# Four edits to an adaLN block with linear attention and a mixture of experts: prefill queue, gate product, last rows of a group, first group's last pass

## The chip, the cores and the metric

One core of a Trainium2 chip runs the whole program. The metric is the device time of one execution in microseconds (us). The engines are TensorE (PE; PEld are its weight loads), VectorE (DVE), ScalarE (ACT), GpSimd (POOL) and SyncE (SP). Every engine works through its own instructions in order and waits on semaphores. DMAs are issued from SP, ACT and POOL, each into a queue of its own; POOL's are indirect (scatter by a table of row numbers).

## The reference

`x` is 2 x 1024 tokens of 512 channels, f32. With `mod = silu(c) @ wmod` in six rows `sa, ca, ga, sb, cb, gb` (the gates `ga`, `gb` floored at 0.25 in magnitude):

```python
h = layernorm(x) * (1 + ca) + sa
x = x + ga * attention(h)          # linear: q, k = elu(h W) + 1; kv = k^T v per head; out = (q kv) z, then Wo
h = layernorm(x) * (1 + cb) + sb
x = x + gb * ffn(h)                # router on h/|h|: softmax, top 2 of 8 experts, weights to sum 1
# expert e: (h @ Wa[e]) @ Wb[e], 512 -> 128 -> 512
```

## The kernel before, in words

The 2048 tokens are 16 tiles of 128 (NT = 16), 8 per batch (TB = 8). The program is written out by hand, engine by engine, and the order within each engine is fixed by the text of its block.

**Projections and attention.** For each tile DVE normalises (`next_norm`, with POOL taking the inverse root, `inverse_std`, L505 and L507), PE transposes h (L1276) and multiplies it by Wk, Wv and Wq in split precision (`project`, L1291: three passes of four matmuls each). ACT and DVE form the feature maps, and PE adds up k^T v (L1342). When a batch is done, `mask_kv` and `make_m` join kv and Wo to one matrix m (L1375). Wo is multiplied by the gate `ga` first: `gate_wo` (L532), one 128x2048 product on POOL per batch. DVE and PE wait for it only at m, but POOL and DVE run beside it.

**The joint stage, `step(i)`, i = 0 to 16.** Step i finishes tile i (`attention(i)`, L1040 adds it to x, `statistics_2`, `modulate_2` writes the normalised row to `rows` with L1047 and L1051), begins tile i + 1 (`normalise_q`, L1019 to L1029; PE's `transpose_qz`, L1399; ACT's `split_qz`, L745; DVE's `rest_of_qz`, L1035), projects tile i + 9 while there is one, and routes: PE transposes the row (L1416) and computes the logits (`route`, L1426). DVE's `choose(i)` (L1059 on) stands at the head of step i + 1. Then come PE's `positions` (L1434, L1435: how many rows of each expert came before), DVE's `end_rows` and `find_slots` (up to L1094), and POOL's `scatter_rows` (L585), which scatters each token's two rows to their expert's slots in a DRAM buffer `slots`.

**Slots and blocks.** The 16 tiles are two groups of 8 (TG). Each group has room for 1024 rows per expert in `slots`; as not every slot is used, the whole buffer is filled beforehand with finite numbers (the prefill, 32,896 KB from `wa_f`). After a group's last tile PE adds up the counts (`totals`, L1441) and DVE makes the tables (`make_tables`, L1102 to L1139) that say for 23 blocks of 128 slots (BLOCKS) which expert and which rows they hold. For each block SP loads the rows (`load_block`, x_blk, five buffers) and, in the first group, the expert's Wa (`load_wa`); PE transposes (L1448), multiplies by Wa (`block_up`, L1460) and Wb (`block_down`, L1474); ACT copies between (L770, L775); ACT (first group, L783) or DVE (second group, `gate_y`, L1161) weighs the result, and POOL scatters it to the tokens' rows in `parts` (`scatter_block`, L593). `find_rows_to` (L1145) on DVE gives the scatter its row numbers. A load waits until the block five before it was transposed, weighed and given its rows.

**Order around the change.** The first group's blocks are spread over steps 9 to 16, three in each, as slots a, b and c:

```python
SLOT_BATCHES = {9: (None, 0, 1), 10: (2, 3, 4), 11: (5, 6, 7), 12: (8, 9, 10), 13: (11, 12, 13),
                14: (14, 15, 16), 15: (17, 18, 19), 16: (20, 21, 22)}
```

In a step PE does positions(i-1), attention(i), block a, transpose_qz(i+1), block b, transpose_h2(i), totals if a group has ended, block c, route(i). SP's order is load_ahead(a), reload_x(i+1) (the x tile again, since q was written over it; it waits for qz(i+1)), load_ahead(b), load_ahead(c). POOL's is inverse_std_2, scatters of the blocks before a and b, inverse_norm, scatter_rows(i-1), the scatter before c.

The second group's 23 blocks follow as a pass of their own (the second pass, index j). Beside it the first group's tiles are finished: from j = 6 on, every second block, SP loads the two `parts` rows of a tile into one of three buffers (`load_parts`, L440), POOL adds them (`add_parts`, L601), and DVE multiplies by the gate `gb` and adds to x (`finish`, L1168, L1171), both one pair of blocks after the load; SP stores the tile. The second group's tiles are finished after the pass from buffers `last_0` and `last_1`.

**SP's queue early on.** SP issues all loads, then four copies that sort Wa by expert, then the prefill (L384), then Wo again for the second batch (`load_wo(1)`, L359), then `reload_x(0)` (L392) and so on.

## Time and profile before

| | us |
|---|---|
| median of 3 runs | 512.51 |
| lowest, highest | 510.77, 516.79 |
| the profiled execution: its own time | 514.36 |
| its span, first to last instruction | 512.6 |
| busy: PE, DVE, ACT, POOL | 401.4, 324.7, 175.2, 182.7 |
| mean granted clock of TensorE | 0.900 |

All rows come from that one profiled execution. In a timeline a line has start, length, engine, line of the kernel, operation, tiles and count; the bracket gives the engine's idle time before it and what ended it. In the chain of waits a line has start, length and what the end of the program waited for at that time. The granted clock is a share of full speed, 2.4 GHz; its lower level is half of it.

### The profile page before, as it was taken

The numbers are of one execution on the slowest core, as the hardware profiler recorded it, in microseconds if no ns is written. First come the engines' busy times: TensorE is split into PE (matmuls) and PEld (weight loads), VectorE is DVE, ScalarE is ACT, GpSimd is POOL, SyncE is SP. The second block draws the span as 40 slices with busy tenths as digits, with TensorE's granted clock in tenths as the row PEclk, the third lists the DMA queues.
The fourth block names the chain that finished last, engine by engine and source line by source line (L and its number), as shares of the span: only waits on it lengthen the run. The fifth ranks groups of instructions, "written<-read, shape, count | busy, mean of one in ns | idle before, by whom it ended". The sixth has DMA issues, their size and how long they took to land.

```text
span 512.6 us, 7259 instructions
## 1 busy us (share of the span) xinstructions
PE 401.4 (78%) x1984; PEld 311.6 (61%) x1984; DVE 324.7 (63%) x791; ACT 175.2 (34%) x366; POOL 182.7 (36%) x226
## 2 busy tenths in 40 slices
PE   5999998698879999697865788888897497757500
PEld 2677776576678888585644677666675465545200
DVE  6877888956678899874778464656534154354427
ACT  1746562133134332331331342445543132222000
POOL 1215543432225434641222223455444133434310
PEclk9999999799989999988985787999988698898955
DMA  8999999999801111110631776766644457657349
GB/s 294 387 391 362 406 422 420 418 418 419 296 0 63 41 44 62 42 62 22 177 110 47 220 155 182 217 202 219 209 132 173 123 151 246 210 196 254 118 160 352
DMA packets 43380, 107.90 MB, mean 210 GB/s; under 512 B 4810, under 2 KB 8906, under 8 KB 39248
## 3 DMA queue, kind: packets, MB, share of 16 engines
q1 hardware_dynamic: 36016, 88.55, 49.9%
q0 software_dynamic: 6240, 16.82, 9.0%
q10 hardware_dynamic: 1088, 2.10, 1.1%
q8 instruction: 16, 0.26, 0.2%
q14 instruction: 20, 0.16, 0.1%
HBM read 50.66 MB, written 60.46 MB: 217 GB/s over the span
## 4 chain that ended last, share of the span: by engine, by line
PE 37%; DVE 28%; issue 12%; DMA 8%; POOL 7%; ACT 4%; SPq 1%; DVEq 1%; POOLq 0%; ACTq 0%
PE bank L1291 13%; PE bank L1474 5%; PE bank L1460 5%; DMA xq<-x 3%; PE bank L1448 3%; DMA x_blk<-slots 3%; PE bank L1426 2%; DVE h L923 2%; DVE rows L1051 2%; DVE y_blk L1161 2%; DVE rows L1047 2%; POOL part L601 2%; PE bank L1270 1%; PE bank L1375 1%; POOL parts L593 1%
## 5 line engine op out<-in xcount | busy, mean ns | idle before, releaser
L593 POOL DMA_INDIRECT parts<-y_blk,blk_to x46 | 46.0, 1000 | 82.8 <-DVE blk_to L1145 46.7
L1474 PE MATMUL bank<-wb_f,upT_blk 128*128 x92 | 51.2, 639 | 17.1 <-DVE y_blk L1161 16.1
L770 ACT ACTIVATE xT_blk<-bank 128x512 f32<-128x512 f32 x46 | 27.4, 596 | 88.5 <-PE bank L1448 88.5
L1291 PE MATMUL bank<-w_hi,hT_hi 128*128 128x512 f32 x192 | 57.4, 421 | 0.0
L1460 PE MATMUL bank<-xT_blk,wa_blk 128*128 128x128 f32 x368 | 54.5, 297 | 0.0
L1291 PE MATMUL bank<-w_lo,hT_hi 128*128 128x512 f32 x192 | 53.5, 401 | 0.1
L1291 PE MATMUL bank<-w_hi,hT_lo 128*128 128x512 f32 x192 | 52.7, 397 | 0.8 <-DVE hT_lo L928 0.8
L1460 PEld LDWEIGHTS bank<-xT_blk,wa_blk 128*128 128x128 f32 x368 | 50.8, 214 | 0.5 <-issue 0.4
L1448 PEld LDWEIGHTS bank<-ident,x_blk 128*128 128x128 f32 x184 | 24.6, 158 | 33.0 <-issue 16.9
L1448 PE MATMUL bank<-ident,x_blk 128*128 128x128 f32 x184 | 32.2, 304 | 14.6 <-issue 7.0
L1291 PEld LDWEIGHTS bank<-w_hi,hT_lo 128*128 128x128 f32 x192 | 37.0, 193 | 9.4 <-DVE hT_lo L928 1.2
L1291 PEld LDWEIGHTS bank<-w_lo,hT_hi 128*128 128x128 f32 x192 | 37.1, 194 | 8.9 <-DVE w_lo L932 0.5
L1291 PEld LDWEIGHTS bank<-w_hi,hT_hi 128*128 128x128 f32 x192 | 34.0, 192 | 6.4 <-issue 1.4
L585 POOL DMA_INDIRECT slots<-rows,slot x32 | 32.9, 1027 | 8.1 <-issue 6.9
L505 POOL TENSOR_SCALAR var_eps<-mean_var 128x1 f32<-128x1 f32 x16 | 12.6, 786 | 56.8 <-DVE mean_var L907 56.5
L513 POOL TENSOR_SCALAR var_eps<-mean_var 128x1 f32<-128x1 f32 x16 | 3.6, 226 | 78.3 <-DVE mean_var L914 78.3
L526 POOL TENSOR_TENSOR k_acc<-k_acc,k_sb 128x512 f32<-128x512 f32 x14 | 22.2, 1588 | 24.8 <-DVE k_sb L958 24.8
L1040 DVE TENSOR_TENSOR xq<-xq,bank 128x512 f32<-128x512 f32 x16 | 10.9, 683 | 31.6 <-PE bank L1291 26.9
L1161 DVE SCALAR_TENSOR_TENSOR y_blk<-bank,x_blk,mods 128x512 f32<-128x512 f32 x23 | 17.2, 749 | 16.8 <-PE bank L1474 16.8
L923 DVE SCALAR_TENSOR_TENSOR h<-h,rstd,mods 128x512 f32<-128x512 f32 x16 | 22.6, 1412 | 7.9 <-POOL rstd L507 7.7
L1474 PEld LDWEIGHTS bank<-wb_f,upT_blk 128*128 128x128 f32 x92 | 15.0, 205 | 20.1 <-issue 20.1
L660 ACT ACTIVATE hT_hi<-bank 128x256 fp32r<-128x256 f32 x32 | 10.4, 377 | 38.8 <-PE bank L1291 34.8
(160 smaller groups left out, 809.6 us busy)
## 6 DMA issues: line engine op xcount, KB each, us to landing
slots<-wa_f SPq DMA_DIRECT2D x1, 32896.0 KB, 86.4
x_blk<-slots SPq DMA_DIRECT2D x46, 257.0 KB, 3.1
wa_blk<-wa_by SPq DMA_DIRECT2D x23, 256.0 KB, 3.6
xq<-x SPq DMA_DIRECT2D x18, 256.0 KB, 3.4
wmod_raw<-wmod SPq DMA_DIRECT2D x4, 1024.0 KB, 15.1
part<-parts SPq DMA_DIRECT2D x16, 256.0 KB, 4.3
out<-xq SPq DMA_DIRECT2D x16, 256.0 KB, 4.6
wmod_raw<-wmod SPq DMA_DIRECT2D x4, 512.0 KB, 5.4
```

The source lines that it names most:

```text
L505: nc.gpsimd.tensor_scalar(var_eps[:], mean_var[:, 1:2], LN_EPS, None, ALU.add).then_inc(var_ready, 1)
L526: nc.gpsimd.tensor_tensor(k_acc[:], k_acc[:], k_sb[:], ALU.add).then_inc(k_added, 1)
L585: nc.gpsimd.indirect_dma_start(out=slots[:, :], out_offset=bass.IndirectOffsetOnAxis(ap=slot[:, n % 2, k:k + 1], axis=0), in_=rows[:, n % ...
L593: nc.gpsimd.indirect_dma_start(out=parts[:, :], out_offset=bass.IndirectOffsetOnAxis(ap=blk_to[:, s:s + 1], axis=0), in_=y_blk[:, s % YBLK ...
L770: nc.scalar.activation(xT_blk[:, s % 2, :], xT_ps[:], ACT.Copy).then_inc(xT_ready, 1)
L923: nc.vector.scalar_tensor_tensor(out=h[:], in0=h[:], scalar=rstd[:, 0:1], in1=shift, op0=ALU.mult, op1=ALU.add).then_inc(h_ready, 1)
L1040: nc.vector.tensor_tensor(xq[:, n, :], xq[:, n, :], attn_ps[:], ALU.add).then_inc(x1_ready, 1)
L1161: nc.vector.scalar_tensor_tensor(out=y_blk[:, s % YBLK, :], in0=y_ps[:], scalar=x_blk[:, s % XBLK, C + 1:C + 2], in1=mods[:, GB, 1, :], op ...
L1291: last = mm(dst, part[:, cols(k)], w_of(k), start=(part is hi and w_of is w_hi_of and k == 0), stop=(part is passes[2][0] and w_of is pass ...
L1448: last = nc.tensor.transpose(xT_ps[:, cols(k)], x_blk[:, s % XBLK, cols(k)], ident[:])
L1460: last = mm(up_ps[:, cols(0)], wa_blk[:, s % WBLK, cols(k)], xT_blk[:, s % 2, cols(k)], start=(k == 0), stop=(k == KC - 1))
L1474: mm(y_ps[:], upT_blk[:, s % 2, :], wb_f[:, bass.ds(e * C, C)], start=True, stop=True).then_inc(y_mm, 1)
```

## The change

1. **Prefill on ACT's queue.** The fill of `slots` leaves SP. ACT issues it in two halves, one per group, between its tiles 5 and 6, once `wa_f` has landed; the first row scatter of each group waits for its own half.
2. **Gate product on VectorE.** `gate_wo` moves from POOL to DVE: for the first batch after tile 6, for the second at the end of step 5, after `find_slots`.
3. **A group's last rows scattered directly.** In steps 8 and 16 DVE does end_rows, find_slots and make_tables right after choose, and POOL scatters these rows at the head of the step. In step 8 PE counts the group behind attention(8), in step 16 behind block 20. `slot` has three buffers for it. In all steps that project no tile and end no group (7 and 9 to 15), positions(i-1) moves behind attention(i), and transpose_qz (and split_qz on ACT) moves ahead of block a.
4. **First group's last pass loosened, in rows of its own.** The two `parts` rows of all eight tiles have rows of their own, which the second group's last pass then takes over (hence its new waits). The loads move to ACT and begin at j = 4; add comes 3 blocks after the load, finish 5 and store 7.

```diff
-        PARTS_FROM = 6
+        PARTS_FROM = 4
...
+        def part_of(j, lag):
+
+            t = (j - PARTS_FROM - lag) // 2
+            return t if (j - PARTS_FROM - lag) % 2 == 0 and 0 <= t < TG else None
...
-    part_0 = block_row("part_0", PARTS, C)
-    part_1 = block_row("part_1", PARTS, C)
-    last_0 = at("last_0", [P, TG, C], F32, U_AT)
-    last_1 = at("last_1", [P, TG, C], F32, U_AT + TG * ROW)
+    part_0 = at("part_0", [P, TG, C], F32, U_AT)
+    part_1 = at("part_1", [P, TG, C], F32, U_AT + TG * ROW)
...
-            sp.dma_start(slots.rearrange("(p m r) c -> p m (r c)", p=P, r=FILL),
-                         wa_f[:].rearrange("p k n -> p (k n)")[:, 0:FILL * ROWLEN].unsqueeze(1).broadcast_to(
-                             (P, G * E * CAP // P // FILL, FILL * ROWLEN))).then_inc(filled, 16)
...
+            stored = 0
             for j in range(BLOCKS):
                 load_ahead(BLOCKS + j)
-                t = (j - PARTS_FROM) // 2
-                if j >= PARTS_FROM and j % 2 == 0 and t < TG:
-                    load_parts(t)
-                    if t >= 2:
-                        store(t - 2)
-            for t in range(TG - 2, TG):
-                store(t)
+                if part_of(j, 7) is not None:
+                    store(stored)
+                    stored += 1
+            for n in range(stored, TG):
+                store(n)
+            sp.wait_ge(out_ready, TG)
             in_all(sp, blk_out, NBLK)
             for n in range(TG // 2):
-                load_last(sp, n, 0, last_0)
+                load_last(sp, n, 0, part_0)
...
-                        if t == TB - 2:
-                            gate_wo(b)
...
-                if n == 0:
-                    pool.wait_ge(filled, 16)
+                if n % TG == 0:
+                    pool.wait_ge(filled[n // TG], 16)
...
+                if i and i % TG == 0:
+                    scatter_rows(i - 1)
...
-                if i >= 1:
+                if i >= 1 and i % TG:
                     scatter_rows(i - 1)
...
+                if part_of(j, 3) is not None:
+                    add_parts(part_of(j, 3))
...
+            def fill_slots(g):
+
+                fill = 4
+                act.dma_start(slots[g * E * CAP:(g + 1) * E * CAP, :].rearrange("(p m r) c -> p m (r c)", p=P, r=fill),
+                              wa_f[:].rearrange("p k n -> p (k n)")[:, 0:fill * ROWLEN].unsqueeze(1).broadcast_to(
+                                  (P, E * CAP // P // fill, fill * ROWLEN))).then_inc(filled[g], 16)
...
             tile(GA + 1, GA + 1)
+            act.wait_ge(wa_in, 16)
+            for g in range(G):
+                fill_slots(g)
...
+            def load_parts(n):
+
+                if n == 0:
+                    in_all(act, blk_out, BLOCKS)
+                    act.wait_ge(x1_ready, NT)
+                for half, dst in ((0, part_0), (1, part_1)):
+                    act.dma_start(dst[:, n, :], parts_t[:, half * NT + n, :]).then_inc(part_in[n], 16)
...
+                if i + 1 < NT:
+                    split_qz(i + 1)
                 if a is not None:
                     block_slot(a)
-                if i + 1 < NT:
-                    split_qz(i + 1)
...
+                if part_of(j, 0) is not None:
+                    load_parts(part_of(j, 0))
             in_all(act, blk_out, NBLK)
+            act.wait_ge(out_ready, TG)
             for n in range(TG // 2):
-                load_last(act, n, 1, last_1)
+                load_last(act, n, 1, part_1)
...
+            def gate_wo(b):
+
+                dve.wait_ge(wo_in, 16 * (b + 1))
+                dve.wait_ge(gates_ready, 2)
+                nc.vector.tensor_tensor(wo_f[:], wo_f[:], mods[:, GA, b, :].unsqueeze(1).broadcast_to((P, KC, C)),
+                                        ALU.mult).then_inc(wo_gated, 1)
...
             dve.wait_ge(x_in[3], 16)
+            gate_wo(0)
             tile(TB - 1, 1)
...
+                if i and i % TG == 0:
+                    end_rows(i - 1)
+                    find_slots(i - 1)
+                    make_tables(i // TG - 1)
                 if i + 1 < NT:
                     normalise_q(i + 1)
...
-                if i >= 1:
+                if i >= 1 and i % TG:
                     end_rows(i - 1)
                     find_slots(i - 1)
+                if t == NT - 2:
+                    gate_wo(1)
                 if i == TB - 1:
                     rest_of_m(1)
                 if t + 1 < NT:
                     rest_of_hT(t + 1)
                 if c is not None:
                     find_rows_to(c)
-                if i and i % TG == 0:
-                    make_tables(i // TG - 1)
 
...
+                if part_of(j, 5) is not None:
+                    finish(part_of(j, 5))
             gate_y(NBLK - 1)
+            finish(TG - 1)
             for n in range(TG, NT):
...
-                if i >= 1:
+                early = t < NT or i % TG == 0
+                if i >= 1 and early:
                     positions(i - 1)
                 if i < NT:
                     attention(i)
+                if i >= 1 and not early:
+                    positions(i - 1)
+                if i and i < NT and i % TG == 0:
+                    totals(i // TG - 1)
+                if i + 1 < NT:
+                    transpose_qz(i + 1)
                 if a is not None:
                     block_slot(a)
-                if i + 1 < NT:
-                    transpose_qz(i + 1)
+                if i == NT:
+                    totals(i // TG - 1)
```

## Rows read from the trace of the kernel before

**Rows 1.** Chain that ended last on the page: shares by engine.

```profile
PE 37%; DVE 28%; issue 12%; DMA 8%; POOL 7%; ACT 4%; SPq 1%; DVEq 1%; POOLq 0%; ACTq 0%
```

**Rows 2.** Stages: length; PE, PEld, DVE, ACT, POOL busy (count); clock; DMA; GB/s.

```profile
147.70:162.75 15.05, 14.86 (x81) 12.50 (x82) 13.14 (x34) 5.39 (x13) 5.47 (x8) 1.00 0.06 19
...
260.87:276.77 15.90, 8.70 (x34) 7.32 (x34) 11.99 (x48) 2.64 (x6) 5.19 (x8) 0.68 0.25 84
294.03:383.79 89.76, 77.17 (x440) 61.11 (x440) 48.56 (x174) 40.36 (x89) 39.42 (x53) 0.92 0.66 190
383.79:403.40 19.61, 10.06 (x47) 6.82 (x47) 7.61 (x41) 4.92 (x11) 8.95 (x9) 0.82 0.44 146
...
428.17:490.53 62.36, 39.58 (x194) 27.32 (x194) 28.94 (x58) 11.64 (x27) 25.36 (x24) 0.87 0.55 186
```

**Rows 3.** Timeline around both gate products (start, us, instruction); line L932 by shape.

```profile
89.44 4.92 DVE L923 SCALAR_TENSOR_TENSOR h<-h,rstd,mods 128x512 f32<-128x512 f32 x1 [0.85 <-POOL rstd L507]
...
94.41 1.12 PE L1276 MATMUL bank<-ident,h 128*128 128x128 f32 x4 [4.04 <-DVE h L923]
...
212.08 4.53 DVE L1024 TENSOR_SCALAR den_eps<-den 128x16 f32<-128x16 f32 x1
...
226.65 0.69 DVE L928 TENSOR_TENSOR hT_lo<-bank,hT_hi 128x512 fp32r<-128x512 f32 x1 [1.42 <-ACT hT_hi L660]
...
L932 DVE TENSOR_TENSOR w_lo<-w_raw,w_hi 128x2048 fp32r<-128x2048 f32 x3 | 6.8, 2285 | 0.0
```

**Rows 4.** DMA issues of the page (KB, us to landing); timeline, first add.

```profile
slots<-wa_f SPq DMA_DIRECT2D x1, 32896.0 KB, 86.4
...
117.67 0.38 SPq L359 DMA_DIRECT2D wo_f<-wo  x1
...
139.85 0.69 DVE L1040 TENSOR_TENSOR xq<-xq,bank 128x512 f32<-128x512 f32 x1 [4.71 <-DMA xq<-x]
...
143.71 1.08 PE L1416 MATMUL bank<-ident,rows 128*128 128x128 f32 x4 [4.85 <-DVE rows L1051]
```

**Rows 5.** Timeline of the step in which the first group is counted.

```profile
264.76 16.23 SPq L392 DMA_DIRECT2D xq<-x  x2
...
267.32 0.69 DVE L1040 TENSOR_TENSOR xq<-xq,bank 128x512 f32<-128x512 f32 x1 [2.59 <-PE bank L1291]
...
272.56 0.17 DVE L1102 TENSOR_TENSOR ex_count<-bank,base_row 128x8 f32<-128x8 f32 x1 [0.49 <-PE bank L1441]
```

**Rows 6.** Timeline, two steps with three blocks; chain of waits in the second.

```profile
312.06 2.05 PE L1291 MATMUL bank<-m_hi,qzT_hi 128*128 128x512 f32 x4
...
342.58 0.39 PE L1434 MATMUL bank<-own_sum,before_it 128*128 128x8 f32 x2 [1.41 <-DVE own_sum L1071]
...
344.38 0.69 DVE L1029 TENSOR_TENSOR qz<-xq,z 128x512 f32<-128x512 f32 x1
...
351.68 0.66 PE L1416 MATMUL bank<-ident,rows 128*128 128x128 f32 x4 [0.81 <-DVE rows L1051]
...
356.73 0.39 PE L1434 MATMUL bank<-own_sum,before_it 128*128 128x8 f32 x2 [1.41 <-DVE own_sum L1071]
...
343.20 2.86 PE bank L1291 x12
```

**Rows 7.** Timeline between the two passes.

```profile
396.17 0.96 POOL L585 DMA_INDIRECT slots<-rows,slot  x1 [0.30 <-issue]
...
403.40 1.09 PE L1448 MATMUL bank<-ident,x_blk 128*128 128x128 f32 x4 [6.96 <-issue]
```

**Rows 8.** Timeline of the second pass; chain of waits in it.

```profile
411.30 0.75 DVE L1161 SCALAR_TENSOR_TENSOR y_blk<-bank,x_blk,mods 128x512 f32<-128x512 f32 x1 [2.04 <-PE bank L1474]
...
428.17 0.75 DVE L1161 SCALAR_TENSOR_TENSOR y_blk<-bank,x_blk,mods 128x512 f32<-128x512 f32 x1 [0.85 <-PE bank L1474]
...
457.00 0.69 DVE L1168 TENSOR_TENSOR part<-part,mods 128x512 f32<-128x512 f32 x1 [3.08 <-POOL part L601]
...
425.62 4.87 DMA x_blk<-slots
```

48 lines of the change are left out of this document (12 added, 36 removed).

## The prediction

> **What bounds the kernel now.** I read the chain of waits first, because the shares of busy time average over stages with different limits. It gives PE 37%, DVE 28%, issue 12%, DMA 8% and POOL 7% [rows 1]: no engine holds the end alone, the engines hand the work to each other. So I cut the span into stages [rows 2] and asked in each which wait ends last. A regular step of the stage with projections and attention (147.70 to 162.75, one of four) takes 15.05 us with PE busy 14.86: PE-bound, and the change leaves its order alone. The step in which the first group is counted (260.87) has PE busy for 8.70 of 15.90 us at a granted clock of 0.68. The six steps with three blocks each (294.03 to 383.79) take 89.76 us with PE busy 77.17. Between the passes (383.79 to 403.40) PE is busy for 10.06 of 19.61 us. In the second pass, from 428.17 to 490.53, it is busy for 39.58 of 62.36. The change touches each of these.
>
> **1. Gate product from POOL to VectorE, twice.** While POOL multiplies wo, a DVE instruction that usually takes 0.75 us takes 4.92, PE then waits 4.04 us for it and resumes slowly, four transposes in 1.12 us [rows 3]. The second time a DVE instruction on 16 columns takes 4.53, against some 0.2 [rows 3]. Both stalls go. The product is added to DVE: the nearest row is the subtraction of the same shape, 2285 ns [rows 3]. First place: it now stands ahead of the statistics of tile 8, whose transposed form PE wants right after tile 7's V projection; nothing hides it there. 4.0 of wait and some 0.5 of low clock saved, 2.3 added: -2.2 us (bounds -5, if it fits into a pause, to 0). Second place: it stands after find_slots, where DVE waits 1.42 us for hT_hi and soon after again for the logits [rows 3], so at most a few tenths show: 4.4 saved, 0.2 added, -4.2 us (bounds -5, with some low clock as at the first place, to -2.1 with the whole product exposed).
>
> **2. Prefill on ACT's queue.** The fill, 32,896 KB, lands 86.4 us after its issue [rows 4]; everything that SP issues behind it waits. The first add of attention waits for its x tile until 139.85, with DVE idle for 4.71 us, and PE then waits 4.85 us for the rows and resumes slowly too, four transposes in 1.08 us [rows 4]. Without the fill in SP's queue, 4.7 us of wait and up to 1.5 of low clock can go. Next late is PE, which has work of its own to within a few tenths of the new time. But the fill does not vanish: ACT issues its two halves between tiles 5 and 6, just before 89.44 [rows 3], so it runs until about 89 + 86 = 175 and shares the DMA engines with wo's reload (1 MB) and that x tile. From the fill's row: 4096 runs of 8 KB over 16 engines in 86.4 us are 0.34 us each, a 2 KB row a quarter of it. wo's reload is issued at 117.67 [rows 4], 17.5 us ahead of the add's earliest time (139.85 - 4.71). One run and one row in turn, the 32 + 8 rows per engine would take 40 x 0.42 = 17 us and some 2 to land, about 1.5 too late; in fair shares of bytes they would be early; with two runs for each row they take 40 x 0.76 = 31, 14 too late, 9 more than now. I take -4.5 us (bounds -6.2 to +9). The scatter of the first rows needs only the first half, at 89 + 43 = 132: in time. The issue on ACT falls in an engine that holds 4% of the chain [rows 1]: nothing.
> The Trainium skill has a rule that speaks against this edit (DMA: Bandwidth & Descriptors, "Queues, rings and completion order"): a DMA engine drains a whole packet of one queue, typically 9 to 17 descriptors, before it turns to the next. No row here shows two queues beside such long runs; by it the gain of this term would be about nil (beside the first rival).
>
> **3. A group's last rows scattered directly.** First group (step at 260.87): end_rows, find_slots and the tables move ahead of normalise_q. On DVE this now reads: choose, slots, then a wait for total, which PE computes only behind attention(8). In the old order DVE used that time for normalise_q and still waited 2.59 us at 267.32 [rows 5]. New: total at 267.5, tables 4.3 us (from 272.56 [rows 5] to the next logits, where the stage of [rows 2] ends) to 271.9, normalise_q 2.6 to 274.5, the add at 274.5 instead of 267.3. Behind it, rows 3.8 us and PE, ACT and route 3.7: next logits at 282.0 instead of 276.77, +5.3 us. The tables are ready earlier, but SP reaches the first block's load only after reload_x(10), which waits for the next qz (the second of the two issues that end at 280.99 [rows 5]); that qz is late by the same 5.3, so nothing is given back. I take +5.3 (bounds 0 to +8).
> Second group (383.79 to 403.40): no attention is in the way. Now PE counts only after blocks 20 and 21, POOL scatters the last rows after two block scatters (396.17), and PE starts the second pass at 403.40 after 6.96 us [rows 7]. New, with some 2.9 us for choose, positions and slots after the logits at 383.79: slots at 386.7, last scatter at 389.1 instead of 396.2, its landing some 7 us earlier; tables at 393 to 394.5, with total behind block 20 alone. Loads start 6.5 us earlier, and a shorter pause spares PE some low clock: -7 us (bounds -4 to -8.5). What POOL, SP and DVE are moved past: block scatters 19 to 21 come later by two scatters or the tables, which their three-deep buffers stand.
>
> **4. Order in the steps with three blocks.** Old PE order: positions, attention, block, transposes of qz, block, transposes of rows, block, route. In a quiet step, from 342.58 to 356.73, 14.15 us, PE waits 1.41 us for own_sum before positions and 0.81 for the rows [rows 6]; the rest is 11.9. (After that short wait the four transposes take 0.66 us; the 1.08 and 1.12 above are the lower clock level.) New: attention first, then positions, then transposes of qz ahead of the first block. The first wait is filled by attention (2.86 us for its 12 matmuls [rows 6]) and the rows come 2 us earlier, as qz's split no longer stands behind a block on ACT. Added is a wait for qz: DVE ends it at 344.38 + 0.69 = 345.07, 3.9 us after PE was done with route (342.58 - 1.41 = 341.17 [rows 6]); with attention and positions PE is done at about 3.4: some 0.6 us with the hand-over. Everything queued behind it on PE, and ACT's split ahead of its block, waits those 0.6. 11.9 + 0.6 = 12.5; six steps 75 us, plus 2.8 for one stretch at the lower level as at 312.06 (four matmuls in 2.05) [rows 6]: 77.8 for 89.76, -12 us (bounds -8 to -15).
>
> **5. The first group's last pass.** In the old pass DVE's finish waits for POOL's add at once, 3.08 us per pair of blocks, while PE waits for DVE [rows 8]: 15 blocks in 62.36 us [rows 2], 4.16 each. Before any part is loaded the first seven y follow each other in 428.17 - 411.30 = 16.87 us, 2.41 each [rows 8]. New: loads three blocks ahead of the add, add two ahead of finish, all eight tiles in rows of their own: no such wait is left. Next late is the ring of five x_blk: y ready, load, transposes. With parts in flight a load took 4.87 us [rows 8]. Parts now come through ACT's queue and don't stand ahead of x_blk, but they share the engines. DVE's 1.4 us per pair and POOL's adds remain. I take 2.85, nearer to the quiet row: 62.4 - 15 x 2.85 = 19.6, -19.5 us (bounds -26 at 2.41 to -10 at 3.5, two thirds of the way from quiet to today). ACT's sixteen more issues lie in an engine that mostly waits for PE here. The tail stays; the new wait of the last loads for the eighth finish ends before the last scatter lands.
>
> **The sum.** -2.2 - 4.2 - 4.5 + 5.3 - 7 - 12 - 19.5 = -44.1. The profiled execution took 514.36 us (span 512.6), the median of the three runs is 512.51; from the profiled one 470.3, from the median 468.4. I say 470.
>
> **Rivals.** (a) The x tile comes late among the fill's runs, two for each row: term 2 becomes +9, 484. For it: long runs, two halves back to back; against it: the load is small. By the Trainium skill's rule above, three turns of up to 17 runs and the 40 rows would take an estimated 3 x 5.8 + 3.4 = 21 us, the gain be about nil and the sum 475. (b) The second pass stays bound by its loads: 3.5 us per block, 480. For it 4.87 us under load [rows 8]; against it the quiet 2.41. (c) SP's queue gets nothing until the fill is through: x at 175 instead of 139.85, +35 instead of -4.5, 510. (d) Slower: the TensorE clock. Steps 10 to 15 start each with a wait on DVE; at 312.06 the clock dropped, and four matmuls took 2.05 us against 2.86 for twelve [rows 6]. If the clock (1.2 instead of 2.4 GHz) stayed low over all six, their 12.5 us would become about 24: +67, 537. It decides from two thirds of this stretch on. Against it: PE will be busier than now, and the stretch's clock is 0.92 [rows 2]. (e) The edit of the first group does nothing (term 3 at 0): 465, inside the range.
>
> **Chances.** Forecast with (e) 0.62; (a) 0.12; (b) 0.16; (c) 0.05; (d) 0.05. The unknown bounds of terms 1, 3, 4 and 5 move the forecast itself by some 14 us to either side; the range 455 to 490 takes in (a) and (b), and leaves (c), (d) and the extremes. About 1% is what a measurement of this kernel can tell from no change. Faster by over 1%: the forecast, (a), (b) and half of (c), 0.92; within 1% the other half, 0.03; slower (d), 0.05.
>
> **What would show it.** Right: no DVE instruction of over 4 us; the first add near 133, without a DMA wait; the next logits after the tables some 5 us later relative to the step before; steps of 12.5 us with no wait for own_sum; the second pass starting 12 us or so after the last logits; y of the second pass 2.8 us apart, finish without a wait for POOL. Wrong: a DMA wait at the first add (a, c), x_blk waits throughout the second pass (b), a granted clock near 0.6 from step 10 on (d), or first block loads soon after the first tables (e).

## The result, and the profile after

The changed kernel takes 493.46 us (median of three runs, 492.36 to 493.60) against 512.51: a ratio of 0.961, 95% interval 0.951 to 0.970. It is faster, as forecast, but by 19 us where 42.5 were forecast from the median, and outside the range 455 to 490. The profiled execution took 493.6 us with a span of 491.9.

The first view is the chain of waits after, by engine. Against [rows 1], DMA has grown from 8% to 13% and "issue" from 12% to 13%; PE, DVE, and with them the work that the edits of order touch, have shrunk.

```profile
PE 35%; DVE 25%; DMA 13%; issue 13%; POOL 7%; ACT 4%; SPq 2%; DVEq 0%; POOLq 0%; ACTq 0%
```

The next view cuts the span of after into the stages of [rows 2] (length; PE, PEld, DVE, ACT and POOL busy with counts; granted clock; DMA share; GB/s).

```profile
173.79:188.82 15.03, 14.84 (x81) 12.46 (x81) 13.14 (x35) 5.74 (x14) 6.14 (x9) 1.00 0.13 46
268.52:289.76 21.24, 9.33 (x35) 7.47 (x36) 12.07 (x48) 2.64 (x6) 5.05 (x8) 0.63 0.17 63
307.51:382.19 74.68, 69.30 (x440) 56.56 (x439) 49.01 (x174) 38.77 (x89) 38.92 (x53) 1.00 0.76 227
382.19:396.16 13.97, 8.41 (x46) 5.47 (x47) 7.61 (x41) 4.93 (x11) 8.96 (x9) 1.00 0.66 203
421.83:469.21 47.38, 35.00 (x194) 23.00 (x194) 36.42 (x57) 11.64 (x27) 27.90 (x24) 1.00 0.74 232
```

The regular step is as it was (15.03 for 15.05). The step in which the first group is counted costs 5.34 us more. The six steps with three blocks take 74.68 for 89.76 us, at full clock. From the last logits to PE's first transposes of the second pass it takes 13.97 us for 19.61. The last 15 blocks take 47.38 for 62.36 us. All these have the forecast's sign and most its size, so most of the missing part lies elsewhere, and a ledger over the whole span finds it. Its marks are the 16 logits instructions and the first and last y (VectorE's weighed result of a block) of the second pass in both traces:

| stretch | before | after | difference | forecast |
|---|---|---|---|---|
| start to first logits | 147.73 | 156.84 | +9.1 | -6.7 |
| first to fifth logits | 60.12 | 62.05 | +1.9 | 0 |
| to the sixth (second gate product) | 20.40 | 15.79 | -4.6 | -4.2 |
| to the eighth | 32.62 | 33.84 | +1.2 | 0 |
| to the ninth (first group counted) | 15.90 | 21.24 | +5.3 | +5.3 |
| to the tenth | 17.26 | 17.75 | +0.5 | 0 |
| to the sixteenth (three blocks each) | 89.76 | 74.68 | -15.1 | -12 |
| to the first y of the second pass | 27.51 | 22.12 | -5.4 | -7 |
| to its last y | 78.49 | 64.15 | -14.3 | -19.5 |
| to the end | 22.81 | 23.44 | +0.6 | 0 |
| sum | 512.6 | 491.9 | -20.7 | -44.1 |

The first stretch alone holds 15.8 of the 23.4 us that are missing. The timeline of after on ACT and its queue shows the first half of why (start, duration, instruction, idle before and what ended it).

```profile
83.29 0.66 ACTq L707 DMA_DIRECT2D slots<-wa_f  x1
...
83.98 18.68 ACTq L707 DMA_DIRECT2D slots<-wa_f  x1
...
102.77 0.60 ACT L654 ACTIVATE exp_k<-bank 128x512 f32<-128x512 f32 x1 [18.01 <-issue]
```

The first issue of the prefill takes 0.66 us, the second 18.68. ACT executes nothing from 84.76 to 102.77: it is held at its own instruction, not by a semaphore ("issue"). The exponential of K behind it, which would have been due near 87.5 (it stands at 87.67 in the kernel before), comes 15 us late. The second half is in the timeline from there to the first router step.

```profile
109.09 2.29 DVE L986 TENSOR_TENSOR wo_f<-wo_f,mods 128x2048 f32<-128x2048 f32 x1
...
126.03 0.38 SPq L362 DMA_DIRECT2D wo_f<-wo  x1
...
148.61 0.69 DVE L1048 TENSOR_TENSOR xq<-xq,bank 128x512 f32<-128x512 f32 x1 [5.12 <-DMA xq<-x]
...
152.47 1.12 PE L1428 MATMUL bank<-ident,rows 128*128 128x128 f32 x4 [5.26 <-DVE rows L1059]
```

The gate product costs DVE 2.29 us, as forecast. wo is issued at 126.03 (117.67 in [rows 4]) and the first add still waits 5.12 us for its x tile (4.71 in [rows 4]); then PE restarts with four transposes in 1.12 us. The 1.9 us of the next stretch stand in one step: that from 156.84 to 173.79 runs at a granted clock of 0.87, the next ones at 1.00. They don't come each time: in no_early8 (below), whose code is the same up to here, the first logits stand at 155.74 and the step behind them takes 15.03 us.

In the first group's step, DVE does what the forecast described: the slots are done at 271.1, then it waits for total, makes the tables, normalises q, and adds only behind all that.

```profile
275.11 0.17 DVE L1110 TENSOR_TENSOR ex_count<-bank,base_row 128x8 f32<-128x8 f32 x1 [4.00 <-PE bank L1453]
...
281.86 0.68 DVE L1048 TENSOR_TENSOR xq<-xq,bank 128x512 f32<-128x512 f32 x1
...
289.76 0.23 DVE L1067 TENSOR_SCALAR logits<-bank,inv_norm 128x8 f32<-128x8 f32 x1 [3.77 <-PE bank L1438]
```

The wait for total of 4.00 us stands where the wait of 2.59 us stood in [rows 5], and tables and normalise_q come behind it instead of beside it.

In a step with three blocks, PE's timeline shows the new order.

```profile
319.74 1.16 PE L1303 MATMUL bank<-m_hi,qzT_hi 128*128 128x512 f32 x4
...
322.56 0.28 PE L1446 MATMUL bank<-own_sum,before_it 128*128 128x8 f32 x2
...
324.21 0.66 PE L1411 MATMUL bank<-ident,qz 128*128 128x128 f32 x4 [1.15 <-DVE qz L1037]
...
329.09 0.60 PE L1428 MATMUL bank<-ident,rows 128*128 128x128 f32 x4
...
332.53 0.70 PE L1303 MATMUL bank<-m_hi,qzT_hi 128*128 128x512 f32 x2
```

positions follow attention without a wait (1.41 us in [rows 6]), the rows' transposes come without one too (0.81), and what is new is the wait for qz, 1.15 us for the 0.6 forecast. From attention to attention (319.74 to 332.53) a step takes 12.79 us.

In the second pass the wait of 3.08 us of [rows 8] is gone, but a pair of blocks takes 6.6 us.

```profile
429.08 0.74 DVE L1169 SCALAR_TENSOR_TENSOR y_blk<-bank,x_blk,mods 128x512 f32<-128x512 f32 x1
...
431.22 0.75 DVE L1169 SCALAR_TENSOR_TENSOR y_blk<-bank,x_blk,mods 128x512 f32<-128x512 f32 x1 [0.95 <-PE bank L1486]
...
433.88 1.86 DVE L1162 COPY wa_blk<-wa_f 128x512 f32 x1 [0.45 <-issue]
...
434.16 1.29 POOL L582 TENSOR_TENSOR part<-part,part 128x512 f32<-128x512 f32 x1
...
435.66 0.74 DVE L1169 SCALAR_TENSOR_TENSOR y_blk<-bank,x_blk,mods 128x512 f32<-128x512 f32 x1
...
440.85 0.66 PE L1460 MATMUL bank<-ident,x_blk 128*128 128x128 f32 x4 [0.80 <-DMA x_blk<-slots]
```

From y to y 2.1 and 4.4 us in turn. A copy of weights that takes 0.43 us elsewhere takes 1.86 beside POOL's add of 1.29, and PE still waits for x_blk in several blocks.

### The profile page after: what moved, and what is told of

It is laid out like the page before. It is cut to its first block, busy times and chain, and to the rows that moved or that the text cites. A ratio compares the mean times of both kernels' runs of the same rounds, so it can differ in the third digit from the quotient of the medians.

```text
span 491.9 us, 7263 instructions
## 1 busy us (share of the span) xinstructions
PE 390.6 (79%) x1984; PEld 303.3 (62%) x1984; DVE 330.2 (67%) x793; ACT 173.5 (35%) x366; POOL 179.0 (36%) x224
## 3 DMA queue, kind: packets, MB, share of 16 engines
q10 hardware_dynamic: 7520, 39.98, 20.3%
## 4 chain that ended last, share of the span: by engine, by line
PE 35%; DVE 25%; DMA 13%; issue 13%; POOL 7%; ACT 4%; SPq 2%; DVEq 0%; POOLq 0%; ACTq 0%
PE bank L1303 11%; PE bank L1472 5%; DMA x_blk<-slots 5%; PE bank L1486 5%; DMA xq<-x 4%; PE bank L1460 3%; PE bank L1438 2%; DVE den L1029 2%; DVE q_ksum L1027 2%; PE bank L1282 2%; DMA parts<-y_blk,blk_to 1%; POOL parts L574 1%; PE bank L1387 1%; DVE qz L1037 1%; POOL k_acc L516 1%
## 5 line engine op out<-in xcount | busy, mean ns | idle before, releaser
L574 POOL DMA_INDIRECT parts<-y_blk,blk_to x46 | 49.5, 1075 | 61.2 <-DVE blk_to L1153 29.7
L1486 PE MATMUL bank<-wb_f,upT_blk 128*128 x92 | 48.4, 608 | 5.0 <-DVE y_blk L1169 3.5
L1472 PE MATMUL bank<-xT_blk,wa_blk 128*128 128x128 f32 x368 | 51.3, 285 | 0.0
L1472 PEld LDWEIGHTS bank<-xT_blk,wa_blk 128*128 128x128 f32 x368 | 47.4, 201 | 1.3 <-DMA wa_blk<-wa_by 0.9
L1460 PEld LDWEIGHTS bank<-ident,x_blk 128*128 128x128 f32 x184 | 22.8, 151 | 36.1 <-DMA x_blk<-slots 23.4
L1460 PE MATMUL bank<-ident,x_blk 128*128 128x128 f32 x184 | 30.7, 293 | 16.7 <-DMA x_blk<-slots 13.5
L734 ACT ACTIVATE qzT_hi<-bank 128x512 fp32r<-128x512 f32 x16 | 9.6, 599 | 62.2 <-PE bank L1411 62.2
L1067 DVE TENSOR_SCALAR logits<-bank,inv_norm 128x8 f32<-128x8 f32 x16 | 3.6, 226 | 40.9 <-POOL inv_norm L555 21.3
L1169 DVE SCALAR_TENSOR_TENSOR y_blk<-bank,x_blk,mods 128x512 f32<-128x512 f32 x23 | 17.2, 747 | 18.6 <-PE bank L1486 18.6
L1354 PE MATMUL bank<-k_sb,v_sb 128*128 128x128 f32 x128 | 18.9, 295 | 11.0 <-DVE k_sb L958 11.0
L654 ACT ACTIVATE exp_k<-bank 128x512 f32<-128x512 f32 x16 | 9.6, 599 | 45.4 <-PE bank L1303 25.1
```

The lines of the kernel that those rows point to most:

```text
L574: nc.gpsimd.indirect_dma_start(out=parts[:, :], out_offset=bass.IndirectOffsetOnAxis(ap=blk_to[:, s:s + 1], axis=0), in_=y_blk[:, s % YBLK ...
L1169: nc.vector.scalar_tensor_tensor(out=y_blk[:, s % YBLK, :], in0=y_ps[:], scalar=x_blk[:, s % XBLK, C + 1:C + 2], in1=mods[:, GB, 1, :], op ...
L1354: last = mm(kv_ps[:, cols(j)], v_sb[:, cols(j)], k_sb[:, cols(j)], start=(t == 0 and j == 0), stop=(t == TB - 1), skip_group_check=True)
L1460: last = nc.tensor.transpose(xT_ps[:, cols(k)], x_blk[:, s % XBLK, cols(k)], ident[:])
L1472: last = mm(up_ps[:, cols(0)], wa_blk[:, s % WBLK, cols(k)], xT_blk[:, s % 2, cols(k)], start=(k == 0), stop=(k == KC - 1))
L1486: mm(y_ps[:], upT_blk[:, s % 2, :], wb_f[:, bass.ds(e * C, C)], start=True, stop=True).then_inc(y_mm, 1)
```

## Experiments on the missing start

**fill_sp: the two halves on SP, where the old kernel issued the prefill.**

```diff
-            for g in range(G):
-                fill_slots(g)            # ACT
...
+            for g in range(G):           # SP, before it waits for m
+                sp.dma_start(slots[g * E * CAP:(g + 1) * E * CAP, :]...).then_inc(filled[g], 16)
```

> The changed kernel with one part undone: the two halves of the prefill are issued by SP again, where the old kernel issued it, instead of by ACT. Theory: ACT stood still for 18.0 us (84.76 to 102.77) because its second issue of 16,448 KB took 18.68 us, and that is why wo's reload came 8.4 us later (126.03 for 117.67) and the first logits 9.1 us later (156.84 for 147.73). Then here ACT has no idle of more than 5 us between 84 and 103, x's tile comes behind the fill in SP's queue as before, the first add stands near 139.9, the first logits near 147.7, and the total is 493.5 - 9.1 - 1.9 (the slower step behind it) = 482.5 us. Rival: ACT's stop has slack and the late tile comes from sharing the DMA engines; then the fill on SP moves nothing in ACT's favour and the total stays at 491 to 495.

484.34 us (ratio 0.946, 0.938 to 0.955, to the kernel before). The first logits stand at 147.06, 9.8 us earlier than in the changed kernel, and ACT has no stop. The rival, that ACT's stop has slack, is out. The x tile still comes last: the first add stands at 139.29 with a longer wait, since DVE is there sooner.

```profile
139.29 0.69 DVE L1043 TENSOR_TENSOR xq<-xq,bank 128x512 f32<-128x512 f32 x1 [7.68 <-DMA xq<-x]
```

**fill_late: the second half of the prefill behind the second attention step, on ACT.**

```diff
-            for g in range(G):
-                fill_slots(g)
+            fill_slots(0)
...
                 if i < NT:
                     copy_row(i)
+                if i == 1:
+                    fill_slots(1)
```

> The changed kernel with ACT issuing only the first group's half of the prefill between tiles 5 and 6, and the second group's half behind the second attention step (some 174 us), long before its first scatter. Theory (the second issue blocks ACT while the first half is still on its way): the first issue takes under 1 us, so does the second, ACT has no stop; the first half is through at about 83 + 43 = 126, so wo and the x tile come nearly undisturbed, the first add stands near 133 without a DMA wait, the first logits near 141.5, 15 us earlier than in the changed kernel, and with 1.9 of the step behind: 476.5 us, up to 6 us more where the late half delays the tiles of steps 2 to 5. Rival (only the sharing of DMA engines counts, ACT's stop is harmless): only the 5.1 us wait of the first add goes, 488 us. Second rival: any issue of 16,448 KB on ACT blocks it for some 18 us; then a stop of 18 us stands in the second step too, and the total is 490 or more.

477.49 us (0.930, 0.923 to 0.937). Both issues take under 1 us (the view has durations least, median, most in ns, then first and last start), the first add needs no wait at all, and the first logits stand at 138.29, 18.6 us earlier than in the changed kernel (the theory had 15).

```profile
L707 ACTq DMA_DIRECT2D slots<-wa_f x2: 549/606/662, 82.8 to 151.3; - x2
```

So the queue is a gain when neither ACT nor the x tile has to wait: from 147.73 to 138.29, of which the gate product is up to 2.1 (gate_pool, below). This run can't tell ACT's stop from the sharing of the DMA engines, as both went.

**fill_one: all bytes at the same place, as one issue.**

```diff
-                act.dma_start(slots[g * E * CAP:(g + 1) * E * CAP, :]..., # two issues of 16,448 KB
+                act.dma_start(slots...                                    # one issue of 32,896 KB
```

> The changed kernel with the whole prefill of 32,896 KB as one issue on ACT at the same place; both groups then wait for all of it. It parts ACT's stop from the sharing of the DMA engines, which is the same as in the changed kernel. Theory: what stops ACT is a further large issue behind unfinished ones (two issues: 18.0 us; eight: 47); a single one passes in under 2 us, as on SP before (1.72 us), ACT has no stop, wo is issued near 115 and the x tile lands some 22 us behind it, first logits at 145 to 149 instead of 156.84. The first scatter then waits for the whole fill until about 172 and holds POOL's queue, so the later steps are no measure; the total 485 to 496. Rival: it is the amount of data that stops ACT; then it stands still for 18 us or more again and the first logits stay at 156 or later.

ACT has no stop (the issue takes 0.66 us), while the DMA engines carry the same 32,896 KB, which land 88.5 us after the issue. wo is issued at 115.65, and the x tile ends DVE's wait at 138.94, 23.3 us later.

```profile
82.76 0.66 ACTq L707 DMA_DIRECT2D slots<-wa_f  x1
...
115.65 0.38 SPq L362 DMA_DIRECT2D wo_f<-wo  x1
...
138.94 0.69 DVE L1047 TENSOR_TENSOR xq<-xq,bank 128x512 f32<-128x512 f32 x1 [5.83 <-DMA xq<-x]
...
147.16 0.23 DVE L1066 TENSOR_SCALAR logits<-bank,inv_norm 128x8 f32<-128x8 f32 x1 [2.40 <-PE bank L1437]
```

First logits at 147.16, inside the expected 145 to 149. This parts the two costs. From fill_late's 138.29 to 147.16 are 8.9 us: 5.83 are the wait for x, 1.5 the stretch behind it (8.22 us at a granted clock of 0.65 for 6.73 at 1.00 in fill_late), and 1.5 stand ahead of wo's issue (115.65 for 114.17), where the clock fell behind the gate product (0.79 from 102 to 110). That last part is not the sharing's: the fill fills the DMA engines in these 8 us in fill_late too, at a clock of 1.00, and the run best (below) shows the same fall. So sharing takes 7.3 us, and ACT's stop takes 147.16 to 156.84, +9.7 us (8.6 to 9.9 by the five traces with this start). The total, 490.38 in one run, is no measure, as the first scatter waits for the whole fill.

**fill_pieces: the same bytes in eight issues.**

```diff
+                for q in range(4):
+                    act.dma_start(whole[:, q * per:(q + 1) * per, :]...).then_inc(filled[g], 16)
```

> The changed kernel with the prefill on ACT in eight pieces of 4,112 KB at the same place; bytes, runs and order stay. It measures what makes ACT stop. In the changed kernel the first issue of 16,448 KB took 0.66 us and the second 18.68, ending 19.4 us after the first began, by when the engines had moved about 7.5 MB. Theory A (an issue goes through while what is on its way stays below some amount, about 25 MB by that reading): the first six pieces take under 1 us each, the seventh waits some 9 us and the eighth some 10, the stop as long as before in all, and the total 492 to 495. Theory B (a second large issue waits for a part of the one ahead, whatever its size): the stop is shorter with small pieces, every piece from the second on waits about equally, and the sum differs from 18 us.

517.61 us in one run, above all six of the kernel before beside it (510.01 to 515.78). The view groups the eight issues of the line (durations least, median, most in ns; first and last start).

```profile
L710 ACTq DMA_DIRECT2D slots<-wa_f x8: 422/8330/9685, 82.7 to 121.0; - x8
```

The issues take 0.42, 0.53, 1.17, 7.01 and then 9.65 to 9.69 us each, about as long as the engines need for one piece (4,112 KB at the 420 GB/s of this stretch are 10.0); ACT stands still for 46.6 us. Theory A expected six free issues, and fails: it is not an amount of bytes. Theory B gets the later issues right, but three pieces pass first.

**sp_same and sp_same_pieces: two halves, and eight pieces, issued by SP at ACT's moment.**

```diff
+            sp.wait_ge(q_parts, TB - 2)
             for g in range(G):
                 sp.dma_start(...)
```

> The changed kernel with the two halves of the prefill issued by SP, but at the moment when the changed kernel's ACT issued them (SP waits for tile 5's query parts, some 84 us). Read are the durations of the two issues. Theory A (the moment and what is on its way decide, whichever engine issues): the second issue takes 18 to 19 us on SP as it did on ACT. Theory B (ACT's queue differs from SP's): it takes 4 us or less, as on SP at 51.6 us (3.56). The total is no measure of either: wo and the x tile now stand behind the fill in SP's queue and land only at about 84 + 88 = 172, the first logits near 180, the total 515 to 525.

> The same with eight pieces of 4,112 KB, as in the run with pieces on ACT, where the first three issues took 0.42, 0.53 and 1.17 us, the fourth 7.04, the others 9.66 to 9.69 each. Theory A: the same on SP, 46 to 48 us for all eight. Theory B: under 15 us for all eight. The total 515 to 525 again.

```profile
L389 SPq DMA_DIRECT2D slots<-wa_f x2: 654/1378/2103, 84.4 to 85.1; - x2
```

```profile
L392 SPq DMA_DIRECT2D slots<-wa_f x8: 372/8506/11047, 84.3 to 124.3; - x8
```

Two halves pass on SP in 0.65 and 2.10 us, as theory B has it; but SP's next issue behind them, wo's, then takes 30.70 us (114.24 to 144.94). Eight pieces take 49.7 us on SP, close to the 46 to 48 of theory A (47.8 on ACT). So SP's queue holds the engine as well, only one issue later in the case of the halves. The totals, 520.70 and 518.91, are in the expected range, as wo and x stand behind the fill. What the room ahead of an issue is counted in stays open: neither bytes, nor runs, nor the number of issues fits all five cases.

**before_fill: the queue edit alone, in the kernel before.**

```diff
-            sp.dma_start(slots.rearrange(...)...).then_inc(filled, 16)
...
+            for g in range(G):
+                fill_slots(g)            # ACT, between tiles 5 and 6
```

> The kernel before with one part of the change alone: the prefill in two halves on ACT's queue between tiles 5 and 6; the gate product stays on POOL, everything else is old. Theory: ACT stands still for some 18 us from 84 on; the stall that POOL's gate product makes in the old kernel (PE starts the next tile's transposes only after 4.04 us of wait, ACT's next split stands at 100.24) lies inside that stop, so the net delay is 4 to 6 us, and the x tile lands some 22 us behind wo's issue: first logits near 153 instead of 147.7, total 517 to 521 us. Rival (the forecast's term by itself): SP's queue is free of the fill, the total falls by up to 6 to 507 to 510.

519.32 us against 514.43 beside it: 1.011 (1.004 to 1.019), within the expected 517 to 521. By itself this edit makes the kernel slower; its first logits stand at 155.33 for 147.73.

## Experiments on the other terms

**gate_pool: fill_late with the gate product back on POOL at both places.**

> The kernel with the second half of the prefill issued late (477.5 us), and the gate product back on POOL at both places. It sizes the forecast's first term, which the changed kernel hides under ACT's stop. Theory: VectorE's product costs 2.2 us at the first place and nothing visible at the second; POOL's costs 4.0 to 4.5 us of stall at each. Back on POOL: +2.2 at the first logits and +4.4 in the step of tile 14, total 484 us (482 to 486). Rival: with wo and x no longer late, the stall at the first place has slack, and only the second counts: 482. Second rival: the product on POOL slows more of VectorE than in the old kernel: over 487.

481.40 us (0.938, 0.930 to 0.945) for 477.49. First logits 140.43 for 138.29: +2.1; fifth to sixth logits 20.08 for 15.80: +4.3. These are the forecast's 2.2 and 4.2. The second is sure, as all runs with the product on VectorE have 15.8 there; the first hangs on the clock, as in best (below), where it fell behind the product on VectorE, the first logits stand at 139.90, and only 0.5 would be left. The stall is that of [rows 3]:

```profile
88.79 4.52 POOL L522 TENSOR_TENSOR wo_f<-wo_f,mods 128x2048 f32<-128x2048 f32 x1
...
88.93 4.92 DVE L935 SCALAR_TENSOR_TENSOR h<-h,rstd,mods 128x512 f32<-128x512 f32 x1 [0.84 <-POOL rstd L497]
```

The total grew by less, 3.9, and in the profiled executions by 1.3: from the last logits to the last y, gate_pool takes 84.35 us and fill_late 89.89, though nothing was edited there (see old_order).

**no_early8: the first group's tables and scatter in the old order.**

```diff
-                if i and i % TG == 0:
+                if i == NT:
                     end_rows(i - 1); find_slots(i - 1); make_tables(i // TG - 1)
```

These lines are DVE's part; the late tables, PE's count and POOL's scatter go back to their old places with it.

> The changed kernel with the first group's last rows, slots, tables and scatter in the old order (the step at 268.52 to 289.76 only); the second group keeps the new order. Theory: the early tables put a wait for total and 4.3 us of tables ahead of the next normalise_q, which made this step 21.24 us for 15.90, and give nothing back behind it; undone, the step is 16 us again and the total 493.5 - 5.3 = 488 us. Rival: the first block loads come correspondingly later and the next step (17.75) grows by as much: total 492 to 495.

487.67 us (0.950, 0.942 to 0.958): 5.8 less than the changed kernel. The step is back at 15.92 us (21.24), and the next one grows by 0.9 (18.63 for 17.75). So half of the change's third edit is a loss of 4.4 us in these two steps. The total is no sharper measure: this trace was 3.0 us ahead at the eighth logits already, where nothing had been edited.

**old_order: fill_late with the order of the forecast's term 4 undone, on PE and on ACT.**

```diff
-                early = t < NT or i % TG == 0
+                early = True
...
-                if i + 1 < NT:
-                    transpose_qz(i + 1)
                 if a is not None:
                     block_slot(a)
+                if i + 1 < NT:
+                    transpose_qz(i + 1)
```

> The kernel with the second half of the prefill issued late (477.5 us), with the change's fourth part undone for the steps that have a next tile: PE counts positions ahead of attention, transposes qz behind the first block, and ACT splits qz behind its block, as before. It sizes that part alone. Theory: the six steps from the tenth logits to the sixteenth go from 74.7 back to about 89.8 us, total 477.5 + 15 = 492 (489 to 495). Rival: part of the 15 us came from the second group's other edits or from a better clock; then the six steps take under 84 us and the total stays under 487.

484.79 us (0.943, 0.938 to 0.949). Two stretches of each trace: the six steps, and the last logits to the first y.

```profile
290.22:376.88 86.66, 74.06 (x440) 58.64 (x440) 48.55 (x175) 40.39 (x89) 38.62 (x52) 0.96 0.68 199
376.88:396.52 19.64, 13.28 (x78) 9.31 (x79) 8.95 (x45) 7.28 (x16) 8.93 (x9) 1.00 0.62 195
```

```profile
287.78:362.46 74.68, 69.28 (x440) 56.54 (x439) 49.01 (x174) 38.80 (x89) 38.62 (x52) 1.00 0.76 225
362.46:385.59 23.13, 18.59 (x78) 14.34 (x79) 8.81 (x45) 7.37 (x16) 8.96 (x9) 0.70 0.54 165
```

The six steps take 86.66 for 74.68 us: the order is worth 12.0, just what the forecast gave it. The other 3.1 us of the table's 15.1 are no gain of the change: before_fill, whose order here is the old one, takes 86.64 us too, and the trace of the kernel before had a lower clock (0.92 in [rows 2]).

```profile
301.22:387.86 86.64, 74.06 (x440) 58.69 (x440) 48.55 (x175) 40.41 (x89) 39.42 (x53) 0.96 0.69 197
```

Not all of the 12.0 are filled waits. A quiet step of old_order takes 14.12 us and one of the new order 12.78; two of its six steps are slow, at a lower clock.

```profile
305.95:320.07 14.12, 11.89 (x74) 9.45 (x74) 8.61 (x31) 6.87 (x15) 6.72 (x10) 1.00 0.69 204
320.07:335.83 15.76, 13.54 (x74) 10.59 (x74) 8.61 (x31) 6.87 (x15) 6.72 (x10) 0.89 0.70 192
```

But the total moves by 7.3 and not by 15 or 12. At the last logits old_order is 14.4 us behind; then fill_late takes 23.13 us to the first y at a granted clock of 0.70, this kernel 19.64 at 1.00, and its second pass is 2.6 us shorter from first to last y (64.19 for 66.76). Neither theory had that. Other traces speak against the order as its cause: gate_pool, with the new order, takes 20.15 us and 64.20.

```profile
369.04:389.19 20.15, 14.34 (x78) 10.84 (x79) 8.61 (x45) 7.24 (x15) 8.72 (x9) 0.92 0.59 186
```

Over the nine traces that have the changed kernel's code in both stretches, the first takes 20.15 to 23.13 us at a clock of 0.92 to 0.70, and both together 84.35 to 90.90; old_order's 83.83 is half a us below that. So most of these 6 us is within what the same code varies by, and not shown to be the order's; what moves the clock there stays open.

**adds_dve, ring8 and ring8_adds: the second pass.** The first moves the add of the parts to VectorE, the second changes one number, the third does both.

```diff
-                nc.gpsimd.tensor_tensor(part_0[:, n, :], part_0[:, n, :], part_1[:, n, :], ALU.add)
+                nc.vector.tensor_tensor(part_0[:, n, :], part_0[:, n, :], part_1[:, n, :], ALU.add)
...
-    XBLK, WBLK, YBLK = 5, 3, 3
+    XBLK, WBLK, YBLK = 8, 3, 3
```

> The changed kernel with the add of the two parts in the second pass on VectorE, ahead of its gate product, instead of on POOL. In the changed kernel a pair of blocks with parts takes 6.55 us (y at 429.08, 435.66, 442.25, 448.83), and VectorE's copy of an expert's weights, 0.43 us elsewhere, takes 1.8 to 2.2 there. Theory: POOL's add slows that copy by 1.5 us, y is late by it, and the x_blk loads behind y too; without it, and with 0.69 more for the add, a pair takes 4.4 (PE's own) to 5.7 us: seven pairs save 6 to 15 us, the total is 479 to 487. Rival: the loads of x_blk bind there (they share the engines with the parts), the pair stays at 6.5 and the total at 492 to 495.

> The changed kernel with a ring of eight x_blk rows instead of five, nothing else. Theory, after the run with the adds on VectorE moved nothing in the second pass (y of all 23 blocks in 64.55 us for 64.15): block s+5 is loaded only once block s is weighed; from y at 437.81 to the transposes of block 17 at 445.95 pass 8.1 us, of which some 6 are the load, and from there 9.5 us to its y: 17.6 us for five blocks, 3.5 each, which is the pace seen. With eight rows the load stands three blocks ahead, PE's waits for x_blk (36.9 us with those on its weight loads) go, and the last seven pairs are bound by VectorE with the slowed copy, some 5.3 to 6 us: total 483 to 489. Rival: the DMA engines are simply full in this stage (share 0.73 over it); then the ring changes nothing: 492 to 495.

> The changed kernel with both edits of the second pass that by themselves moved nothing there: eight x_blk rows, and the adds of the parts on VectorE. Theory: two limits of nearly the same pace cover each other. With the adds on VectorE the copy takes 0.43 us, but the loads of the five-deep ring bind (waits of up to 2.35 us); with eight rows these waits are gone, but y waits for VectorE behind the slowed copy, and a pair still takes 6.58 us. With both, VectorE has some 4.8 us of work in a pair and PE 4.4: a pair takes 4.8 to 5.4, seven pairs save 8 to 12 us against the ring alone, total 479 to 483 us. Rival: a third limit (DMA bandwidth, the scatter of y) holds the pair at over 6 us: total 488 to 493.

| run | us | ratio to before (95%) | first to last y | two blocks |
|---|---|---|---|---|
| changed kernel | 493.46 | 0.961 (0.951 to 0.970) | 64.15 | 6.58 |
| adds_dve | 490.87 | 0.957 (0.949 to 0.964) | 64.55 | 5.5 to 8.6 |
| ring8 | 490.72 | 0.955 (0.949 to 0.962) | 62.67 | 6.58 |
| ring8_adds | 484.17 | 0.946 (0.942 to 0.950) | 57.26 | 5.51 |

In adds_dve the copy takes its 0.43 us again, but PE waits up to 2.35 us for x_blk; the theory for it fell, and what the rival named, the loads, is what binds (the total is 1 us under its 492 to 495).

```profile
434.89 0.66 PE L1455 MATMUL bank<-ident,x_blk 128*128 128x128 f32 x4 [2.35 <-DMA x_blk<-slots]
...
435.96 0.43 DVE L1155 COPY wa_blk<-wa_f 128x512 f32 x1 [0.46 <-issue]
```

In ring8 these waits are gone, and y waits for the slowed copy; here too the theory expected more.

```profile
430.18 1.99 DVE L1162 COPY wa_blk<-wa_f 128x512 f32 x1 [0.32 <-issue]
432.09 0.74 DVE L1169 SCALAR_TENSOR_TENSOR y_blk<-bank,x_blk,mods 128x512 f32<-128x512 f32 x1
```

With both, DVE goes through a pair without a slow copy:

```profile
435.47 0.74 DVE L1162 SCALAR_TENSOR_TENSOR y_blk<-bank,x_blk,mods 128x512 f32<-128x512 f32 x1
...
436.42 0.43 DVE L1155 COPY wa_blk<-wa_f 128x512 f32 x1
437.62 0.75 DVE L1162 SCALAR_TENSOR_TENSOR y_blk<-bank,x_blk,mods 128x512 f32<-128x512 f32 x1 [0.78 <-PE bank L1481]
...
440.98 0.75 DVE L1162 SCALAR_TENSOR_TENSOR y_blk<-bank,x_blk,mods 128x512 f32<-128x512 f32 x1
```

A pair takes 5.51 us where 4.8 to 5.4 were expected, and the total is 484.17 for 479 to 483: the mechanism holds, the size was a little less. The two limits had nearly the same pace, so taking away either one showed the other. The pass itself is the measure here: some 2 us of each of the three totals' gains lie ahead of it, between the last logits and the first y (20.1 to 20.3 for 22.12), where the same code varies as much.

**best: late half, old order of the first group, ring of eight, adds on VectorE.**

> What the runs so far point to, together: the changed kernel with the second half of the prefill issued late, the first group's tables in the old order, eight x_blk rows and the adds of the parts on VectorE. Theory: the places are apart and the gains add: 493.5 - 16.0 (late half) - 5.8 (old order of the first group) - 10 (second pass) = 462 us, 458 to 466. Rival: with the first stages shorter the block loads or the clock take some of it back: over 468.

459.71 us over six runs (458.63 to 461.69), 0.897 (0.894 to 0.900) of the kernel before, and well under the changed kernel's 493.46. The places are apart and the gains add.

## Why the forecast was wrong, step by step

- **Term 2, the step that failed**: "The issue on ACT falls in an engine that holds 4% of the chain [rows 1]: nothing." The issue's duration was taken for that of any other; the second one took 18.68 us, and ACT's next tile, wo and x stood behind it: +9.7 us at the first logits (fill_one against the changed kernel). An engine's small share of the chain says that it is not late now, not that it can be held for 18 us.
- **The same term, the x tile**: it came late among the fill's runs, as rival (a) had it, but by less than its +9. From wo's issue to the add pass 22.6 us (126.03 to 148.61), in fill_one 23.3, where one run and one row in turn gave 17 + 2. That took the forecast gain of 4.5 us and some 1.5 more: in fill_one, without ACT's stop, the first logits stand 0.6 us ahead of the kernel before, and the gate product alone gives up to 2.1. Undisturbed, the term together with the gate product's first place is worth -9.4 (fill_late; -7.8 in best) and not -6.7. The Trainium skill's rule of whole packets in turn (DMA: Bandwidth & Descriptors, "Queues, rings and completion order"), by which an estimated 21 us, or 23 with the same 2 to land, and a gain of about nil stood beside the forecast, was nearer to 22.6 than one in turn; no run here shows the packets themselves.
- **Term 1**: -2.1 and -4.3 by gate_pool for -2.2 and -4.2. Right, the first place with the doubt on the clock said there.
- **Term 3**: first group +5.3, as forecast, by no_early8 too; but the next step gives 0.9 back, where the forecast had nothing, so 4.4 are left. Second group -5.4 for -7, within the bounds; no run took it alone, and the traces with the same code give -4.4 to -7.4.
- **Term 4**: right in its mechanism, and in part by luck in its size. The waits for own_sum and for the rows are gone, and the sum of 12.0 came (old_order). But the wait for qz was 1.15 us instead of 0.6, so a quiet step gained 1.3 us where 1.65 was forecast; the last of the six, without a next qz, took 11.06 us, which the forecast did not have; and the 2.8 us that it kept for a stretch at the lower clock, a size that no row gives, did not come.
- **Term 5, mis-sized**: -15.0 over the last 15 blocks for -19.5; 3.16 us per block, not 2.85, between the forecast and rival (b) with its 3.5. The forecast named the ring of x_blk and DVE's 1.4 us per pair; what it left out was that POOL's add now runs beside DVE's copy of weights and makes it 1.8 to 2.2 us. Either alone held the pass at 62.7 to 64.6 us (ring8, adds_dve). The Trainium skill has such a stall (SBUF — State Buffer, "Who interferes with whom": of two instructions of VectorE and GpSimd that want the same pair of ports, the later one waits for the whole of the other). In size the trace agrees roughly: the slowed copy shown takes 1.86 us against 0.43 + 1.29 = 1.72, and each of the six ends 0.29 to 0.30 us after POOL's add. In order it doesn't, as the copies' records begin 0.19 to 0.64 us before POOL's add.
- **Rival (d)** did not come: the clock was 1.00 over the six steps. **Rival (c)** neither: with its own queue the x tile did get a share; an x tile behind the whole fill stands only in the two sp_same runs, for another reason, as both are in one queue there, and the add is at 171.66.

The miss of 23.4 us is thus 15.8 at the first logits, 5.8 in the second pass and its tail, 1.6 between the passes and 3.6 of small delays behind the first stretch, less 3.5 by which the stretches of terms 1 and 4 came out better than forecast in these two traces. Of the 15.8, 9.7 are ACT's stop and some 6 the x tile. One of the forecast's side sums is off without weight: with two runs for each row the tile would be 31 + 2 - 17.5 = 15.5 us late, not 14.

## What to carry to other kernels

Moving a long transfer to another engine's queue moves the transfer's back-pressure too: count what that engine has to do while the transfer runs, split the transfer by when it is needed rather than into pieces issued at once, and issue the later part when the first is through. When removing a limit shows nothing, look for a second one of the same pace before giving up the first: either edit of the second pass alone moved its 64 us by at most 1.5, less than the same code varies by, both together by 6.9. And a reordering that fills a wait in one step can put the same work on the path in another, so each place of an edit is priced by itself.

## What the hardware showed that was not expected

- One issue of 32,896 KB went through in 0.66 us on ACT. The same bytes in two issues held ACT for 18.0 us, in eight for 46.6. On SP at the same moment two halves took 2.75 us together, but the next issue 30.70; eight pieces 49.7.
- Between the passes the granted clock was 0.70 (23.13 us, fill_late) to 0.92 (20.15 us, gate_pool) with the same code there, and 1.00 (19.64 us) in old_order. Of 14 us by which fill_late led old_order at the last logits, 6 were gone at the end.
- VectorE's copy of weights (128x512, 0.43 us) took 1.77 to 2.22 us in six places beside GpSimd's add of the same shape, and 0.42 to 0.46 throughout once the add was on VectorE (adds_dve).
